# Rows, dots, scores and the first pair's affine at other places of the slot in a graph network

**Profiler page.** How to read it: one execution, slowest core, us unless ns; L and a number is a source line. 1 busy time by engine, 2 the same in 40 slices (tenths; PEclk the granted TensorE clock), 3 DMA queues, 4 the chain that set the end, 5 groups by cost and what they waited for, 6 DMA issues and landing times.

```text
span 1684.9 us, 34698 instructions
## 1 busy us (share of the span) xinstructions
PE 1557.9 (92%) x10560; PEld 1411.2 (84%) x10560; DVE 1383.2 (82%) x3550; ACT 1210.2 (72%) x2095; POOL 1148.5 (68%) x1553
## 2 busy tenths in 40 slices
PE   3999999999999899999999999989999999999995
PEld 2888888888888888888888888878888888888885
DVE  6688878888888788887887888788888888888874
ACT  5677777777777677667777677667777777777753
POOL 3367767775676666665666566676777787877786
PEclk9899999999999999999999999999999999999998
DMA  6422242223221321122112211221122211221121
GB/s 209 157 88 76 76 137 89 76 85 129 89 76 60 107 86 51 51 69 83 51 52 80 72 51 51 97 80 64 51 82 81 90 64 65 87 101 63 64 64 51
DMA packets 72940, 137.13 MB, mean 81 GB/s; under 512 B 7216, under 2 KB 44976, under 8 KB 72752
## 3 DMA queue, kind: packets, MB, share of 16 engines
q1 hardware_dynamic: 72752, 134.90, 23.7%
HBM read 101.33 MB, written 33.55 MB: 80 GB/s over the span
## 4 chain that ended last, share of the span: by engine, by line
DVE 36%; PE 30%; issue 24%; POOL 4%; ACT 3%; DMA 1%; DVEq 1%; POOLq 0%; ACTq 0%; SPq 0%
PE ps_hid L771 10%; PE ps_acc L838 10%; DVE hid_lo L997 6%; PE ps_turn L785 5%; DVE dot_junk L900 5%; DVE h L981 4%; DVE dot_junk L903 3%; DVE score L916 3%; PE ps_turn L850 3%; DVE stats L958 3%; DVE mv L962 2%; POOL rstd L456 2%; ACT hid_hi L682 2%; DVE h L975 2%; DVE ps_acc L975 2%
## 5 line engine op out<-in xcount | busy, mean ns | idle before, releaser
L838 PE MATMUL ps_acc<-w_hi,hid_hi 128*128 128x256 f32 x1536 | 449.2, 292 | 66.4 <-DVE h L981 56.9
L838 PE MATMUL ps_acc<-w_hi,hid_lo 128*128 128x256 f32 x1536 | 434.3, 283 | 0.0
L838 PE MATMUL ps_acc<-w_lo,hid_hi 128*128 128x256 f32 x1536 | 434.3, 283 | 0.0
L675 ACT ACTIVATE hid<-ps_hid,b_col 128x512 f32<-128x512 f32 x384 | 263.1, 685 | 166.6 <-PE ps_hid L771 164.8
L838 PEld LDWEIGHTS ps_acc<-w_hi,hid_hi 128*128 128x128 f32 x1536 | 291.3, 190 | 81.2 <-DVE h L981 66.6
L771 PE MATMUL ps_hid<-ht_hi,w_hi 128*128 128x512 f32 x768 | 315.8, 411 | 0.0
L454 POOL TENSOR_TENSOR var<-mv,eps_t 128x2 f32<-128x2 f32 x224 | 70.1, 313 | 358.2 <-DVE mv L962 358.0
L771 PE MATMUL ps_hid<-ht_hi,w_lo 128*128 128x512 f32 x768 | 305.1, 397 | 0.0
L771 PE MATMUL ps_hid<-ht_lo,w_hi 128*128 128x512 f32 x768 | 304.6, 397 | 0.0
L997 DVE TENSOR_TENSOR hid_lo<-hid,hid_hi 128x512 fp32r<-128x512 f32 x288 | 263.3, 915 | 48.4 <-ACT hid_hi L682 48.1
L838 PEld LDWEIGHTS ps_acc<-w_lo,hid_hi 128*128 128x128 f32 x1536 | 292.1, 190 | 0.0
(11 more groups left out here) (75 smaller groups left out, 3497.3 us busy)
## 6 DMA issues: line engine op xcount, KB each, us to landing
adj_t<-in_adj SPq DMA_DIRECT2D x16, 1024.0 KB, 6.9
x_mid<-x_new SPq DMA_DIRECT2D x32, 512.0 KB, 3.0
no_edge<-masks SPq DMA_DIRECT2D x32, 512.0 KB, 4.7
x_t<-x_mid SPq DMA_DIRECT2D x32, 512.0 KB, 4.2
x_res<-x_mid SPq DMA_DIRECT2D x32, 512.0 KB, 5.2
x_t<-in_x SPq DMA_DIRECT2D x16, 512.0 KB, 6.3
masks<-no_edge SPq DMA_DIRECT2D x16, 512.0 KB, 3.0
x_res<-in_x SPq DMA_DIRECT2D x16, 512.0 KB, 7.3
```

The source lines that it names most:

```text
L675: nc.scalar.activation(hid[:, k % G_RING, :], ps_hid[k % F1_BANKS][:, :], ACT.Gelu, bias=b1_col[:, u.layer, k:k + 1]).then_inc(hid_set, st ...
L838: mm = nc.tensor.matmul(ps_acc[pair][:, half * D:(half + 1) * D], g[:, k, cols], w[:, k, :], start=(n == 0), stop=(n == len(terms) - 1))
```

**Timings so far.**

| what | value |
|---|---|
| time, median of 3 runs | 1687.68 us |
| time of the profiled execution | 1686.65 us |
| its span | 1684.9 us |
| mean granted TensorE clock | 0.989 of full speed |
| TensorE matmul busy | 1557.9 us (92%) |
| VectorE busy | 1383.2 us (82%) |
| ScalarE busy | 1210.2 us (72%) |
| GpSimd busy | 1148.5 us (68%) |
| DMA, mean | 81 GB/s |
| VectorE's idle time until pt_hi, ht_hi, hid_hi of ScalarE | 114.3, 74.9, 48.1 us |
| TensorE's idle time in `feed` until h of VectorE | 56.9 us, 46 times |

**Computes.**

```python
mask = adjacency_matrix.astype(jnp.float32) + jnp.eye(n, dtype=jnp.float32) > 0
x = node_features
for l in range(attn_w.shape[0]):                      # 3 layers
    si = x @ attn_w[l, :d]
    sj = x @ attn_w[l, d:]
    scores = si[:, :, None] + sj[:, None, :] + attn_b[l]
    scores = jnp.where(scores >= 0, scores, 0.2 * scores)
    scores = jnp.where(mask, scores, -jnp.inf)
    attn = jax.nn.softmax(scores, axis=-1)
    agg = jnp.einsum('bij,bjd->bid', attn, x)
    h = layernorm(x + agg, g1[l], beta1[l])
    ff = jax.nn.gelu(h @ W1[l] + b1[l], approximate=False) @ W2[l] + b2[l]
    x = layernorm(h + ff, g2[l], beta2[l])
...
x = _layernorm(x + _L0_gnn_ref(x, adj, ...), axis=-1)
```

**Change tried.** The rows x_t get two buffers, are loaded three units ahead, and are signalled by two semaphores, for even and odd units. Dots 0 to 2 of the unit three ahead stand at the end of VectorE's slot, and dot 3 of unit w after block 1 of the next slot. Scores 0 and 1 stand in block 4, score 2 in block 5, score 3 and the shifts in block 6, and the transposes that spread s_j in block 3 of TensorE. The affine of v's first pair stands in block 6 ahead of the low part of block 7, and that of the second pair after its moments; `feed` 2 waits for all four tiles of h. h's first pair is turned ahead of `feed` 2 and its second pair behind it. The softmax writes over score, and prob goes. ScalarE does the leaky step ahead of the split of x, and GpSimd scales the first pair of prev ahead of its second hidden block.

```diff
-        x_t = sb("x_t", [P, NT, D])
+        x_t = sb("x_t", [P, 2, NT, D])
...
-        prob = sb("prob", [P, NT, N])
...
-            for i in range(-2, L * B + 2):
-                slot(unit(i - 2), unit(i - 1), unit(i), unit(i + 1), unit(i + 2))
+            for i in range(-3, L * B + 2):
+                slot(unit(i - 2), unit(i - 1), unit(i), unit(i + 1), unit(i + 2), unit(i + 3))
...
+            def load_rows(u):
+
+                source, layer_before = source_of_x(u)
+                if u.has_before(2):
+                    sp.wait_ge(dotted, u.at - UNIT)
+                    sp.wait_ge(x_lo_set, u.at - UNIT)
+                load_x(x_t[:, u.parity], source, layer_before, x_in[u.parity])
...
+                if prev:
+                    scale_rows(prev, 0)
                 if old and last(old):
                     scale3(old, 1)
...
                 if prev:
-                    scale_rows(prev, 0)
+                    shift_rows(prev, 0)
                 if v:
                     rstd_of(v.at, 1, moments1, mv1, var1, rstd1, rstd1_set, 4)
-                if prev:
-                    shift_rows(prev, 0)
...
                 if w:
+                    leaky(w)
                     split_x(w)
-                    leaky(w)
...
                 if t == 2 and next_unit:
-                    pe.wait_ge(h_set, next_unit.at + steps(2, NT))
+                    pe.wait_ge(h_set, next_unit.at + UNIT)
...
-                pe.wait_ge(h_set, u.at + steps(4 - 2 * pair, NT))
+                pe.wait_ge(h_set, u.at + steps(2 * pair + 2, NT))
...
-                    if w and k == 6:
+                    if w and k == 3:
                         spread_sj(w)
                 if u:
                     feed(u, 0, v)
                     feed(u, 1, v)
+                if v:
+                    turn_h(v, 0)
+                if u:
                     feed(u, 2, v)
                 if v:
-                    turn_h(v, 0)
                     turn_h(v, 1)
...
-                    if w and k in (1, 2):
-                        dots(w, 2 * k - 2)
-                        dots(w, 2 * k - 1)
+                    if w and k == 1:
+                        dots(w, NT - 1)
...
-                    if w and FT - NT <= k < FT - 1:
-                        scores(w, k - (FT - NT))
+                    if w and k == 4:
+                        scores(w, 0)
+                        scores(w, 1)
+                    if w and k == 5:
+                        scores(w, 2)
+                    if w and k == 6:
+                        scores(w, 3)
+                        shifts(w)
+                    if v and k == 6:
+                        affine1(v, 0)
                 if v:
                     residual1(v, 1)
                     moments(v.at, 1, y1_set, y1_row, stats1, mv1, moments1)
-                if w:
-                    scores(w, NT - 1)
-                    shifts(w)
                 if w and w.is_first():
                     split_first_weights()
                 if v:
                     affine1(v, 1)
-                    affine1(v, 0)
                 if v:
                     h_lo(v, 0)
                     h_lo(v, 1)
+                if n:
+                    for t in range(NT - 1):
+                        dots(n, t)
```

More of the change, by code:

```diff
@@ L59, in has_before, with loads_of_parity @@
         return self.at >= n * UNIT
+    def loads_of_parity(self):
+        return self.at // (2 * UNIT) + 1
     def first_of_layer(self):
@@ L185, in gnn_program @@
         adj_in = sem("adj_in")
-        x_in = sem("x_in")
+        x_in = [sem("x_in_even"), sem("x_in_odd")]
         x_res_in = sem("x_res_in")
@@ L307, in load_x, with load_mask @@
                     sp.wait_ge(stored, layer_before)
-                    sp.dma_start(tile[:, :, :].rearrange("p t d -> p (t d)"), source).then_inc(signal, 16)
+                    sp.dma_start(tile.rearrange("p t d -> p (t d)"), source).then_inc(signal, 16)
                 else:
-                    sp.dma_start(tile[:, :, :], source).then_inc(signal, 16)
-            def load_prepare(u):
+                    sp.dma_start(tile, source).then_inc(signal, 16)
+            def load_rows(u):
                 source, layer_before = source_of_x(u)
+                if u.has_before(2):
+                    sp.wait_ge(dotted, u.at - UNIT)
+                    sp.wait_ge(x_lo_set, u.at - UNIT)
+                load_x(x_t[:, u.parity], source, layer_before, x_in[u.parity])
+            def load_mask(u):
                 at = u.at
@@ L316, in load_prepare @@
                     adj_source = node_rows(adj_rows, u.graph16 * (N // UNIT))
-                    if u.is_first():
-                        load_x(x_t, source, layer_before, x_in)
                     if u.has_before():
@@ L330, in load_prepare @@
                         .then_inc(masked, 16)
[L331 to L335, removed]
             def store_mask(u):
@@ L350, in load_residual @@
                     sp.wait_ge(y1_set, at)
-                load_x(x_res, source, layer_before, x_res_in)
+                load_x(x_res[:, :, :], source, layer_before, x_res_in)
             def load_first(u):
@@ L394, in _ @@
             sp.dma_start(attn_b_bc[:, :], attn_b.partition_broadcast(P)).then_inc(attn_in[0], 16)
-            load_prepare(Unit(0, 0, 0, B))
+            load_rows(Unit(0, 0, 0, B))
+            load_mask(Unit(0, 0, 0, B))
             load_weights(0)
@@ L399, in _, with slot @@
                 sp.dma_start(b1_col[:, :, :], b1.rearrange("l (k p) -> p l k", p=P)).then_inc(b1_in, 16)
-            def slot(old, prev, u, v, w):
+            def slot(old, prev, u, v, w, n):
                 if v and v.first_of_layer() and v.layer > 0:
                     load_weights(2 * v.layer + 1)
-                if w and not w.is_first():
-                    load_prepare(w)
+                if n and not n.is_first():
+                    load_rows(n)
                 if v:
@@ L415, in slot @@
                     store_mask(w)
+                if n and not n.is_first():
+                    load_mask(n)
                 if prev and last(prev):
@@ L447, in split_x @@
                 pool.wait_ge(x_hi_set, u.at + UNIT)
-                tt(x_lo[:, :, :], x_t[:, :, :], x_hi[:, :, :], ALU.subtract).then_inc(x_lo_set, UNIT)
+                tt(x_lo[:, :, :], x_t[:, u.parity], x_hi[:, :, :], ALU.subtract).then_inc(x_lo_set, UNIT)
             def rstd_of(u_at, pair, moments, mv, var, rstd, signal, of):
@@ L632, in exps @@
                 if u.has_before():
-                    act.wait_ge(turned, u.at)
                     act.wait_ge(recip_set, u.at)
@@ L637, in exps @@
                     act.wait_ge(leaked, u.at + steps(t + 1, NT))
-                    nc.scalar.activation(prob[:, t, :], score[:, t, :], ACT.Exp, bias=shift[:, t:t + 1],
+                    nc.scalar.activation(score[:, t, :], score[:, t, :], ACT.Exp, bias=shift[:, t:t + 1],
                                          accum_out=denom[:, t:t + 1]).then_inc(prob_set, steps(1, NT))
             def split_x(u):
-                act.wait_ge(x_in, u.at + UNIT)
+                act.wait_ge(x_in[u.parity], u.loads_of_parity() * UNIT)
                 if u.has_before():
                     act.wait_ge(agg_done, u.at)
-                nc.scalar.activation(x_hi[:, :, :], x_t[:, :, :], ACT.Copy).then_inc(x_hi_set, UNIT)
+                nc.scalar.activation(x_hi[:, :, :], x_t[:, u.parity], ACT.Copy).then_inc(x_hi_set, UNIT)
             def prob_hi(u, jt):
@@ L785, in turn_prob @@
                     mm = nc.tensor.transpose(ps_turn[jt % 2][:, it * P:(it + 1) * P],
-                                             prob[:, it, jt * P:(jt + 1) * P], ident[:, :])
+                                             score[:, it, jt * P:(jt + 1) * P], ident[:, :])
                 mm.then_inc(turned, steps(1, NT))
@@ L893, in dots @@
                         dve.wait_ge(attn_in[u.layer], 16 if u.layer else 32)
-                    dve.wait_ge(x_in, u.at + UNIT)
+                    dve.wait_ge(x_in[u.parity], u.loads_of_parity() * UNIT)
                     if u.has_before():
@@ L899, in dots @@
                     dve.wait_ge(dotted, u.at + steps(2 * t - 2, 2 * NT))
-                v_.tensor_tensor_reduce(dot_junk[:, 2 * t % 4, :], x_t[:, t, :], attn_w_bc[:, u.layer, 0, :],
+                v_.tensor_tensor_reduce(dot_junk[:, 2 * t % 4, :], x_t[:, u.parity, t, :], attn_w_bc[:, u.layer, 0, :],
                                         1.0, attn_b_bc[:, u.layer:u.layer + 1], ALU.mult, ALU.add,
                                         s_i[:, t:t + 1]).then_inc(dotted, steps(1, 2 * NT))
-                v_.tensor_tensor_reduce(dot_junk[:, (2 * t + 1) % 4, :], x_t[:, t, :], attn_w_bc[:, u.layer, 1, :],
+                v_.tensor_tensor_reduce(dot_junk[:, (2 * t + 1) % 4, :], x_t[:, u.parity, t, :], attn_w_bc[:, u.layer, 1, :],
                                         1.0, 0.0, ALU.mult, ALU.add,
@@ L912, in scores @@
```

(8 more changed lines are left out.)

**After the run.** Slower: a run takes 6.4% more time than it did.

The changed kernel takes 1796.09 us (median of 4 runs, 1794.71 to 1796.69) against 1687.6 us; the ratio is 1.0642, with a 95% interval of 1.0623 to 1.066. It is slower by 108.5 us.

What follows compares the result with a forecast made beforehand. VectorE's in-order program and TensorE together were taken to set a 33.3 us slot; -0.4 + 1.7 to 3.2 + 1.3 - 0.9 + 0.3 over some 46 slots, taken as 110 us, gave 1797 us, between 1735 and 1850.

Steps and rivals of the forecast that it cites:

- Taking three pairs of dots out buys some 0.4 us a slot: VectorE before block 3: its low part comes some 0.4 us earlier, not 2 to 3, as ScalarE's high part ends at 805.65 us.
- The dots cost nothing at the slot's end: End of VectorE's slot: three of four pairs of dots go where VectorE waits for ScalarE anyhow; no cost in the sum.
- The affine ahead costs 1.7 to 3.2 us: VectorE's path to h of the second pair: first pair's affine adds 3.2 us beside GpSimd's work, about 1.7 without.
- The latency of the rstd, 1.3 us, stands open: VectorE, from last moments to rstd: score 3 and the shifts move ahead, leaving 1.3 us a slot unfilled.
- TensorE gets back 0.9 us: TensorE's second matmul: one turn of h is done before its third tile, so about 0.9 us a slot returns.
- The spread of s_j costs some tenths: TensorE's slot: the spread, now in the middle, costs some tenths, taken as 0.3 us a slot.
- TensorE's wait is at the third tile, for h of the second pair: TensorE's second matmul: third tile starts only when VectorE has finished h of the second pair, after waiting 1.23 us.
- 2.0 to 3.5 us a slot, over 46 slots: Whole kernel: the terms' sum per slot, giving 90 to 160 us in all, of which 110 was taken.
- The other side, VectorE's throughput as the limit (1640 us): Whole slot: VectorE's throughput alone limits it, dots fill 2.4 us idle, TensorE closes 1.2 us; chance of faster 0.09.

**Why the prediction was right.**

The forecast was 1797 us, and the kernel took 1796.1. Its reason held: what the change adds to VectorE's in-order path ahead of h and of the last low part (block 7) is more than what taking the dots out ahead of it gives. The main cause is the first pair's affine, the last step of the first normalization, moved ahead of the low part of block 7 and of the second pair. Done alone on the kernel before, it takes 1753.0 us against 1687.6, and lengthens a steady slot of layers 1 and 2 from 33.50 to 35.04 us, where the whole change comes to 35.43. That 1797 lies within 1 us of the measured time is luck, as the point on the sum over 46 slots shows. Point by point:

- *Taking three pairs of dots out buys some 0.4 us a slot, since ScalarE's high part of block 3 comes no earlier.* Right in layers 1 and 2. With the loads and dots alone changed, VectorE's path from the low part of block 3 to h of the second pair fell by 0.42 us and the whole slot by 0.75, from 33.50 to 32.75. VectorE, having nothing else in its order, waited 3.3 us in front of block 3, in the changed kernel 3.75.
- *The dots cost nothing at the slot's end, where VectorE waits anyhow.* Wrong outside of the steady slots of layers 1 and 2, and this step was not argued from a row there. In layer 3 GpSimd is still at the third residual and the low part of x, and holds the dots: alone they take the slot there from 34.25 to 38.76 us, and the time to 1717.5. At the boundaries between layers GpSimd splits the weights. VectorE's timeline and GpSimd's at the first boundary of the changed kernel:

```profile
617.53 4.71 DVE L909 CUSTOM_DVE_ANT_0 dot_junk<-x_t,attn_w_bc 128x256 bf16<-128x256 f32 x1
```
```profile
617.43 4.54 POOL L442 TENSOR_TENSOR w_lo<-adj_t,w_hi 128x2048 fp32r<-128x2048 f32 x1 [0.52 <-ACT w_hi L609]
```

  One dot of 0.42 us takes 4.71, until GpSimd's subtraction is over at 621.97 us, and TensorE then waits 6.0 us for the low parts of the probabilities. It takes the dots and the affine together: over the four boundary slots this wait is 3.03 us in the mean with the whole change, and 0.55 us, as before, with the dots alone, with the affine alone and with either of them undone; why they meet only together stays open. In layer 3 of the changed kernel the dots are the smaller part of the loss, as far as TensorE's waits show it; these are, in the 12 slots of its middle, before and after:

```profile
PE ps_acc L838 <- DVE h L981: 15.4, 12, 1.6
PE ps_acc L838 <- DVE hid_lo L997: 6.0, 12, 0.5
```
```profile
PE ps_acc L842 <- DVE hid_lo L1003: 33.0, 12, 2.8
PE ps_turn L789 <- DVE pt_lo L940: 10.3, 12, 1.1
PE ps_acc L842 <- DVE h L987: 3.0, 4, 0.8
```

  Of the 33.1 us by which these slots are longer together, 14.6 are waits on the path of the affine, for block 7 and h, and 10.3 waits for the probabilities behind the dots. The rest was not sized; in 8 of the 12 slots, and in none before, some matmuls ran at 1.2 GHz.
- *The affine ahead costs 1.7 to 3.2 us.* Right, at the low end: its instructions take 1.67 us in the changed kernel, where GpSimd is idle by then, and 2.2 us with the affine alone changed, where GpSimd works beside their start. VectorE's path grew by 2.12 us with it alone.
- *The latency of the rstd, 1.3 us, stands open.* Right: VectorE waits 1.29 us for it. With score 3 and the shifts put back there, the path falls by 0.77 us and slots of layers 1 and 2 from 35.43 to 34.50 us, 0.93. (The whole kernel then takes 1826.5 us, since in layer 3 ScalarE waits at score 3 with its later work behind it, and the slot there is 42.13 us.)
- *TensorE gets back 0.9 us.* No row stood behind this. The part of the slot outside VectorE's path fell by 0.58 us, from 20.88 to 20.30, both with the affine and the turns of h alone and with the whole change. That bears it out in kind; which wait gave it back was not shown.
- *The spread of s_j costs some tenths.* Its place was not run by itself, and neither were the new orders on ScalarE and GpSimd.
- *TensorE's wait is at the third tile, for h of the second pair.* Only half right. Of TensorE's waits in the second matmul 117.5 us are now for the low part of block 7, which stands behind the same affine, in the first tile, and 17.7 us for h. This doesn't change the sum, as both stand on the same path: with the affine behind block 7 instead of ahead of it the wait goes back to the third tile (117.3 us there) and the kernel takes 1817.3 us, not less.
- *2.0 to 3.5 us a slot, over 46 slots.* The total of 108 us is within it, but by two errors that cancel: the slots of layers 1 and 2 lost 1.93 us, a little under the lower bound, and layer 3 and the boundaries 2.7 to 2.8 us. In these the dots, which the sum held to be free, and the lower clock, which it left out, came on top of the affine.
- *TensorE's lower clock* was not in the sum. In 14 of the 28 steady slots of layers 1 and 2 some matmuls ran at 1.2 GHz; such slots mostly last 35.6 us and the others 35.1. That is some 7 us (14 times 0.5) and not more, as the slow matmuls use time in which TensorE would have waited for h: it waits some 0.75 us for h in each of the 14 other slots, and not at all in the slow ones.
- *The other side, VectorE's throughput as the limit (1640 us),* is out: VectorE's busy time fell by 133 us and the kernel was slower. What sets the slot is what stands in VectorE's order, work and waits, ahead of the last low part and of h.

In layers 1 and 2 the parts can be followed on VectorE's path: 12.62 us before, +2.12 with the affine alone, -0.42 with the dots alone, and +0.77 for score 3 and the shifts (by putting them back), make 15.09 of the 15.13 us measured. Whole times don't add up like this. The affine alone costs 65.4 us, and the dots alone cost 29.9. With only the affine undone in the changed kernel it still took 1769.0 us, 27.1 less: the path fell by 1.69 us, but the first pair's affine, back at the end, met GpSimd's low part of x, TensorE waited 1.31 us a slot for it, and the rest of the slot grew by 1.74 us. With the dots and the spread put back it took 1850.7 us, 54.7 more. So the affine's 65.4 us is what it costs the kernel before, and not a share of the 108.5 us.

**What to carry to other kernels.**

On an engine that works in order, moving work out of a busy stretch gains only up to the next wait in that stretch: look up when its next input is ready before counting the moved work as won. Work moved ahead of what another engine waits for costs about its own time there (2.12 us of path for 2.2 us of affine), and work that filled a latency leaves the latency open when it is moved away. A place that is idle in one stage of a kernel may not be so in another: look at one slot of each layer and at the boundaries, and at what GpSimd does there. Doing one part of a change alone and undoing it alone are two questions: here the affine cost 65 us on the kernel before, and taking it out of the changed kernel gave back 27.

**What the runs showed of the hardware.**

- VectorE instructions with both inputs in SBUF stood until a long GpSimd subtraction on SBUF was over: a dot of 0.42 us took 4.71 and ended 0.3 us after GpSimd's 4.54 us subtraction, and the affine's second half took 3.00 us beside one of 2.56 us. The half of the affine that reads PSUM took 0.87 us for two beside GpSimd's work, as it did beside none. The Trainium skill, on the page "SBUF — State Buffer", section "Who interferes with whom", says that a VectorE instruction with two SBUF inputs contends with a GpSimd instruction that reads SBUF, and in the section "Summary: rules for kernel authors" that the second one to issue is fully blocked until the first is over; the traces agree, with the 4.71 us above.
- In the slot shown TensorE's granted clock fell to 0.50 about 0.9 us behind a wait of 2.37 us, and 15 matmuls started 0.21 us apart. This came in 14 of the 28 steady slots of layers 1 and 2; a wait of 2.3 us stands in all of them, and the other 14 kept 1.00. With waits of 1.23 us in `feed` 2, as before the change, it stayed at 1.00 in all 28. In the kernel with the dots put back, a wait of 2.56 us was followed by 26 such matmuls, and the mean clock was 0.916.
